# Transposing 13 tiles of x on TensorE and projecting 24 V units of the last head pair inside its own attention

**Profile.** How to read it: one execution, slowest core, us unless ns; L and a number is a source line. 1 busy time by engine, 2 the same in 40 slices (tenths; PEclk the granted TensorE clock), 3 DMA queues, 4 the chain that set the end, 5 groups by cost and what they waited for, 6 DMA issues and landing times.

```text
span 2764.6 us, 52209 instructions; the slowest of 8 cores (2736.5 to 2764.6 us)
## 1 busy us (share of the span) xinstructions
PE 2582.1 (93%) x17090; PEld 1495.9 (54%) x17090; DVE 1132.1 (41%) x2495; ACT 1293.5 (47%) x1841; POOL 56.7 (2%) x81
## 2 busy tenths in 40 slices
PE   0868789999999999999999999999999989999999
PEld 0323334446666666666666666666666644444444
DVE  5846567743333233233233233233233223544443
ACT  4735445541155555555555555555555575111110
POOL 0000000000000000000000000000000000000000
PEclk9989999999999999999999999999999999999999
DMA  9499999967452352352352352352322194434332
GB/s 301 124 208 236 199 224 238 250 152 171 148 120 74 110 125 76 108 124 76 109 123 75 110 123 76 108 124 78 115 70 77 32 224 122 129 109 121 109 98 76
DMA packets 325254, 364.14 MB, mean 132 GB/s; under 512 B 204160, under 2 KB 269712, under 8 KB 312720
## 3 DMA queue, kind: packets, MB, share of 16 engines
q1 hardware_dynamic: 266144, 293.63, 38.4%
q0 software_dynamic: 58864, 67.19, 13.0%
HBM read 276.96 MB, written 67.11 MB: 124 GB/s over the span
## 4 chain that ended last, share of the span: by engine, by line
PE 81%; DMA 7%; DVE 5%; issue 3%; ACT 2%; SPq 1%; DVEq 0%; POOL 0%; ACTq 0%; POOLq 0%
PE ps L493 23%; PE ps L490 16%; PE ps L533 9%; PE ps L518 8%; PE ps L571 8%; PE ps L585 8%; PE ps L454 7%; DMA xqTb<-xqb 4%; ACT Pt L711 2%; PE ps L507 1%; DMA s_y1own<-y1b 1%; DMA stage<-wfT 1%; DVE st_am L767 1%; DVE bn L759 1%; DVE wq L844 1%
## 5 line engine op out<-in xcount | busy, mean ns | idle before, releaser
L711 ACT ACTIVATE Pt<-ps,negc 128x512 bf16<-128x512 f32 (+3 forms) x1280 | 784.3, 624 | 658.1 <-PE ps L518 647.2
L490 PE MATMUL ps<-wv_sl,ylstr 128*128 128x256 bf16 x4096 | 604.9, 273 | 0.0
L493 PE MATMUL ps<-ylstr,wk_sl 128*128 128x512 bf16 x2048 | 565.9, 379 | 0.0
L454 PE MATMUL ps<-wq,xqTb 128*128 128x512 bf16 x1920 | 436.1, 391 | 63.5 <-DMA xqTb<-xqb 61.5
L533 PE MATMUL ps<-Vh,Pt 128*128 128x129 bf16 x4352 | 460.8, 222 | 34.9 <-ACT Pt L711 10.8
L533 PEld LDWEIGHTS ps<-Vh,Pt 128*128 128x128 bf16 x4352 | 339.2, 98 | 225.1 <-issue 81.9
L518 PE MATMUL ps<-Qt,Kt 128*128 128x512 bf16 (+3 forms) x1280 | 448.3, 351 | 0.3
L490 PEld LDWEIGHTS ps<-wv_sl,ylstr 128*128 128x128 bf16 x4096 | 380.8, 98 | 92.0
L454 PEld LDWEIGHTS ps<-wq,xqTb 128*128 128x128 bf16 x1920 | 191.6, 100 | 308.0 <-issue 95.8
L493 PE MATMUL ps<-ylstr,wq_sl 128*128 128x512 bf16 x1024 | 286.9, 379 | 0.0
L493 PEld LDWEIGHTS ps<-ylstr,wk_sl 128*128 128x128 bf16 x2048 | 185.3, 98 | 149.4
(11 more groups left out here) (99 smaller groups left out, 1677.0 us busy)
## 6 DMA issues: line engine op xcount, KB each, us to landing
ylstr<-s_ylT SPq DMA_DIRECT2D x64, 2048.0 KB, 8.3
xbuf<-x SPq DMA_DIRECT2D x29, 1024.0 KB, 7.5
stage<-wfT SPq DMA_DIRECT2D x16, 1024.0 KB, 31.8
s_y1own<-y1b POOLq DMA_DIRECT2D x16, 1024.0 KB, 13.5
s_ylT<-ylnT POOLq DMA_DIRECT2D x32, 512.0 KB, 8.6
ybuf<-s_y1own SPq DMA_DIRECT2D x16, 1024.0 KB, 5.0
y_out<-ybuf SPq DMA_DIRECT2D x16, 1024.0 KB, 4.6
wk_sl<-wkT POOLq DMA_DIRECT2D x8, 1024.0 KB, 17.6
```

Source lines behind the costliest of these rows:

```text
L454: mm = e.matmul(bank(n % 8), xqT_of(t)[:, ic, :], wq[:, ic, oc * 512:(oc + 1) * 512], start=(ic == 0), stop=(ic == NIC - 1))
L490: mm = e.matmul(pbank[n % 2][:, 0:256], ylstr[m % 3][:, j, ic, :], wsl[st]["v"][:, ic, :], start=(ic == 0), stop=(ic == NIC - 1))
L493: mm = e.matmul(pbank[n % 2], wsl[st][kind][:, ic, j * 128:(j + 1) * 128], ylstr[m % 3][:, :, ic, :], start=(ic == 0), stop=(ic == NIC - 1))
L711: a.activation(out=Pt[g % 4][:, off:512], in_=Sps[g % 3][:, off:512], func=AF.Exp, bias=negc[hg % 2][:, dc:dc + 1]).then_inc(a_exp, 1)
```

**Starting point.**

- time, median of 3 runs: 2775.13 us (lowest 2773.06)
- profiled execution, its own time: 2766.14 us
- its span (slowest core): 2764.6 us
- spans of the 8 cores: 2736.5 to 2764.6 us
- mean granted TensorE clock, slowest core: 0.983
- TensorE matmul busy: 2582.1 us (93%)
- ScalarE busy: 1293.5 us (47%)
- VectorE busy: 1132.1 us (41%)
- bytes moved: 364.14 MB, mean 132 GB/s
- chain that ended last, by engine: PE 81%, DMA 7%, DVE 5%, issue 3%, ACT 2%

**Reference program.**

```python
def ffn(x, weight):                       # weight: [2048, 2048]
    w_scale = max(mean(abs(weight)), 1e-6)
    w_quant = clip(round(weight / w_scale), -1, 1)          # ternary
    a_scale = max(abs(x), axis=-1)                          # per row
    x_quant = clip(round(x * 127 / a_scale), -127, 127)
    return (x_quant @ w_quant.T) * (w_scale * a_scale / 127)

def attn(x, wq, wk, wv, wo):              # 16 heads of 128, causal softmax
    q, k, v = heads(x @ wq.T), heads(x @ wk.T), heads(x @ wv.T)
    return join(softmax(causal(q @ k.T / sqrt(128))) @ v) @ wo.T

x = L0_attn_x                             # [4, 4096, 2048] float32
x = x + 0.5 * ffn(layernorm(x), L0_ffn_weight)
x = x + attn(layernorm(x), wq, wk, wv, wo)
x = x + 0.5 * ffn(layernorm(x), L0_ffn_weight)
```

**Patch.** Four things. (1) The quantised x of tiles 3 to 15 is transposed by TensorE in two halves of 8 blocks, in the middle of the FFN of the tile before, into two PSUM banks, and copied to SBUF by ScalarE; the FFN uses the other six banks in rotation. (2) In stage 1 the stores of y1 and of the transposed rows move from GpSimd's queue to SyncE's, and the stores of the ternary weight move from tiles 17 to 24 to tiles 4 to 11. (3) The V units of six of the eight row blocks of the last pair (24 units) become a batch of their own, put between the first 80 steps of the last pair's attention; their six blocks of 2 MB are streamed a second time for it. (4) The two weights of stage 3 are loaded in pieces, into buffers that come free at different times.

```diff
+def on_pe(t):
+    return 3 <= t < OWN
+def ffn_bank(n):
+    return n if n < 8 else n % 6
+LATE_V = (1, 5, 2, 6, 3, 7)
+BATCH = [[u for t5 in range(8) for u in units(t5)] for hg in range(NHG - 1)]
+BATCH.append([u for t5 in (0, 1, 2, 3, 5, 6, 7, 4) for u in units(t5, t5 not in LATE_V)])
+BATCH.append([("v", tc, t5) for t5 in LATE_V for tc in range(4)])
...
+def filled(g, s):
+    if g == NHG:
+        return min(N_FILL[g], (s + 1) * 12 // 5)
...
         @blk.sync
...
+            store_y1(0)
             for t in range(2, NT):
                 if t + 3 < NT:
                     load_x(t + 3)
-                if t + 1 < NT:
+                if t + 1 < NT and not on_pe(t + 1):
                     trans_x(t + 1)
+                if t - 1 < OWN:
+                    store_y1(t - 1)
                 if t == 2:
                     trans_y(0)
+                if t == 3:
+                    store_ylT(0)
+                if t >= 3:
+                    store_ylT(t - 2)
                 trans_y(t - 1)
-                if t >= 17 and t < 25:
+                if t >= 4 and t < 12:
...
                     y.dma_start(s_wq[c, :, :].rearrange("c p f -> p c f"), wq[:, c, :]).then_inc(l_wqst, 16)
...
+            y.wait_ge(p_u, UB[NHG])
+            y.wait_ge(p_nrm, NN * NHG)
+            load_wq(0, 0, 4)
+            load_wq(1, 4, 2)
+            m0 = SB[NHG]
+            load_stream(m0 + 3)
+            store_attn(NHG - 1, 0)
+            load_stream(m0 + 4)
+            load_stream(m0 + 5)
             store_attn(NHG - 1, 1)
+            y.wait_ge(p_u, UB[NHG + 1])
+            load_wq(2, 6, 8)
+            load_wq(3, 14, 2)
...
         @blk.gpsimd
...
-            g.dma_start(u2[:, :, :], woT.rearrange("(c p) o -> p c o", p=128)).then_inc(l_wo, 16)
+            for piece, c in ((0, slice(0, 12)), (1, slice(12, 16))):
+                g.dma_start(wo_piece[piece][:, :, :], woT.rearrange("(c p) o -> p c o", p=128)[:, c, :]).then_inc(l_wo, 16)
...
         @blk.tensor
...
+            def turn_x(t):
+                e.wait_ge(a_xq, t + 1)
+                for hf in range(2):
+                    if t == 3:
+                        e.wait_ge(v_y1, 8)
+                    else:
+                        e.wait_ge(a_tr, 2 * (t - 4) + hf + 1)
+                    for kk in range(8):
+                        ic = hf * 8 + kk
+                        mm = e.transpose(trb[hf][:, kk * 128:(kk + 1) * 128],
+                                         xqb[t % 2][:, ic * 128:(ic + 1) * 128], identb[:, :])
+                    mm.then_inc(p_tr, 1)
...
             for t in range(2, NT):
-                for oc in range(4):
-                    ffn_chunk(t, oc)
+                ffn_chunk(t, 0)
+                ffn_chunk(t, 1)
+                if on_pe(t + 1):
+                    turn_x(t + 1)
+                ffn_chunk(t, 2)
+                ffn_chunk(t, 3)
...
-                fill = projections(hg + 1) if hg + 1 < NHG else iter(())
+                fill = projections(hg + 1)
...
         @blk.scalar
...
+            def evac_x(t):
+                a.wait_ge(p_ffn, 4 * (t - 2) + 4)
+                for hf in range(2):
+                    a.wait_ge(p_tr, 2 * (t - 3) + hf + 1)
+                    a.copy(xqTb[t % 2][:, hf * 8:(hf + 1) * 8, :].rearrange("p c n -> p (c n)"), trb[hf]).then_inc(a_tr, 1)
...
                 sig2_of(t - 1)
                 yln_of(t - 1)
+                if on_pe(t + 1):
+                    evac_x(t + 1)
                 if t + 2 < NT:
                     xq_of(t + 2)
```

More of the change, by code:

```diff
@@ L30, with trx, units, uid @@
 MAGIC = 12582912.0
[L34 to L40, removed]
+def on_pe(t):
+    return 3 <= t < OWN
+def trx(t):
+    return 16 * sum(not on_pe(r) for r in range(t % 2, t + 1, 2))
+def ffn_bank(n):
+    return n if n < 8 else n % 6
+LATE_V = (1, 5, 2, 6, 3, 7)
+def units(t5, v=True):
+    return ([("k", 0, t5), ("k", 1, t5)] + ([("q", 0, t5), ("q", 1, t5)] if t5 < 4 else [])
+            + ([("v", tc, t5) for tc in range(4)] if v else []))
+BATCH = [[u for t5 in range(8) for u in units(t5)] for hg in range(NHG - 1)]
+BATCH.append([u for t5 in (0, 1, 2, 3, 5, 6, 7, 4) for u in units(t5, t5 not in LATE_V)])
+BATCH.append([("v", tc, t5) for t5 in LATE_V for tc in range(4)])
+UB = [sum(len(b) for b in BATCH[:g]) for g in range(len(BATCH) + 1)]
+NORMED = [[n for n, u in enumerate(b) if u[0] != "v"] for b in BATCH]
+NN = len(NORMED[0])
+STREAM = [list(dict.fromkeys(u[2] for u in b)) for b in BATCH]
+SB = [sum(len(b) for b in STREAM[:g]) for g in range(len(BATCH) + 1)]
+ALL_STREAM = [(g, t5) for g, b in enumerate(STREAM) for t5 in b]
+def uid(hg, unit):
+    g = hg if unit in BATCH[hg] else hg + 1
+    return UB[g] + BATCH[g].index(unit)
+def stream_end(m):
+    g, t5 = ALL_STREAM[m]
+    return UB[g] + max(n for n, u in enumerate(BATCH[g]) if u[2] == t5) + 1
 STEPS = [(qg, dc, side, k) for qg in range(4) for dc in range(2) for side in range(2) for k in range(4 * qg + 4)]
@@ L51, with unit_ends @@
 F_END = [4 * min(t + 3, OWN) + 4 * (t + 1) for t in range(OWN)]
-def unit_ends():
+def unit_ends(g):
     ends, n = [], 0
-    for u in range(NU):
-        n += 8 if UNITS[u][0] == "v" else 16
+    for u in range(len(BATCH[g])):
+        n += 8 if BATCH[g][u][0] == "v" else 16
         ends.append(n)
-        n += u - 2 in NORMED
+        n += u - 2 in NORMED[g]
     return ends, n
-UNIT_END, N_FILL = unit_ends()
+UNIT_END, N_FILL = zip(*(unit_ends(g) for g in range(len(BATCH))))
 GROUP_FILL = 8
[L68 to L74, removed]
+def filled(g, s):
+    if g == NHG:
+        return min(N_FILL[g], (s + 1) * 12 // 5)
+    n = sum(f <= s for f in FIRST)
+    return GROUP_FILL * n + (N_FILL[g] - GROUP_FILL * NG) * (s + 1) // NS
+DONE_AT = [[min(s for s in range(NS) if filled(g, s) >= end) for end in UNIT_END[g]] for g in range(len(BATCH))]
 def build():
@@ L150, in build @@
         a_xq = sem("a_xq")
+        a_tr = sem("a_tr")
         a_sq = sem("a_sq")
@@ L164, in build @@
         p_ffn = sem("p_ffn")
+        p_tr = sem("p_tr")
         p_u = sem("p_u")
@@ L235, in build @@
         chsc = [at(f"chsc{i}", 162 + i, [128, 512], BF16) for i in range(2)]
[L237 to L243, removed]
+        wo_piece = [at("wo_a", 0, [128, 12, D], BF16), at("wo_b", 152, [128, 4, D], BF16)]
+        wq_piece = [at(f"wq2_{i}", kb, [128, n, D], BF16) for i, (kb, n) in enumerate(((168, 4), (57, 2), (65, 8), (49, 2)))]
+        wo_row = [(p, i) for p, n in zip(wo_piece, (12, 4)) for i in range(n)]
+        wq_row = [(p, i) for p, n in zip(wq_piece, (4, 2, 8, 2)) for i in range(n)]
+        ybuf = [at(f"ybuf{i}", kb, [128, D]) for i, kb in enumerate((184, 192, 100, 108, 116))]
+        xmC = at("xmC", 124, [128, D])
+        xq2b = [at(f"xq2b{i}", 132 + 4 * i, [128, D], BF16) for i in range(2)]
+        xq2T = [at(f"xq2T{i}", 140 + 4 * i, [128, NIC, 128], BF16) for i in range(2)]
+        atb = [at(f"atb{i}", kb, [128, NIC, 128], BF16) for i, kb in enumerate((200, 148))]
         ps = ctx.enter_context(nc.psum_tensor("ps", [128, 4096], F32))
@@ L248, in bank @@
             return ps[:, i * 512:i * 512 + n]
+        trb = [bank(6).bitcast(BF16), bank(7).bitcast(BF16)]
         Sps = [bank(0), bank(1), bank(2)]
@@ L270, in trans_x @@
                 if t >= 3:
-                    y.wait_ge(p_ffn, 4 * max(t - 2, 1) + 4)
+                    y.wait_ge(p_ffn, 4 * (t - 2) + 4)
                 y.dma_start_transpose(out=xqT_of(t)[:, :, :], in_=xqb[t % 2][:, :]).then_inc(l_trx[t % 2], 16)
@@ L282, in load_stream @@
             def load_stream(m):
-                t5 = m % 8
+                g, t5 = ALL_STREAM[m]
                 if m < 8:
@@ L293, in load_stream @@
                 if m >= 3:
-                    y.wait_ge(p_u, NU * ((m - 3) // 8) + UIDX[("v", 3, (m - 3) % 8)] + 1)
+                    y.wait_ge(p_u, stream_end(m - 3))
                 y.dma_start(ylstr[m % 3].ap().rearrange("p q c n -> p q (c n)"),
@@ L305, in _, with store_ylT, store_y1 @@
             load_x(4)
+            def store_ylT(t):
+                y.wait_ge(l_tr[t % 2], 16 * (t // 2 + 1))
+                y.dma_start(s_ylT[t, :, :], ylnT[t % 2].ap().rearrange("p c n -> p (c n)")).then_inc(l_ylT[t % 2], 16)
+            def store_y1(t):
+                y.wait_ge(v_y1, 4 * t + 4)
+                y.dma_start(s_y1own[t, :, :], y1b[t % 2][:, :]).then_inc(l_y1st[t % 2], 16)
+            store_y1(0)
             for t in range(2, NT):
@@ L309, in _ @@
                     load_x(t + 3)
-                if t + 1 < NT:
+                if t + 1 < NT and not on_pe(t + 1):
                     trans_x(t + 1)
+                if t - 1 < OWN:
+                    store_y1(t - 1)
                 if t == 2:
                     trans_y(0)
+                if t == 3:
+                    store_ylT(0)
+                if t >= 3:
+                    store_ylT(t - 2)
                 trans_y(t - 1)
-                if t >= 17 and t < 25:
```

(137 more changed lines are left out.)

**Effect.** Faster: a run takes 0.68% less time than it did.

The changed kernel takes 2748.64 us (median; lowest 2744.01) beside 2774.1 us for the kernel before in the same rounds: ratio 0.9932, 95% interval 0.9913 to 0.9952. The profiled execution took 2749.39 us, its span is 2747.8 us. Executions in which one die ran at a lower clock are left out of the ratio but not of the two medians, so the ratio gives a gain of about 19 us where the medians are 25 us apart. The forecast was 69.

The account below looks back on a forecast made before the run. The prediction counted TensorE's work and waits, with DMA limiting stage 1 and ScalarE's exp pacing the last pair. From 2775 us it took 47 for stage 1 and 22 for the V units: 2706 us, 2670 to 2745 in eight of ten cases.

Parts of the forecast that it names:

- the growth of the last pair's attention: Last pair's attention: packing 42 us of V units into its first 80 steps overfills them, adding 12 to 26 us.
- the way to end slower: Last pair: 65 us of transfer stall TensorE; with stage 1 still DMA-bound, about 2800 us; over 2% slower 0.03.
- Stage 1, forecast 47 us: Stage 1: 47 us come back, of at most 69, when tiles 3 to 15 skip x's transposing DMA.
- TensorE stops waiting for the transposed x: Stage 1: waits for x's transposing DMA, 61.5 us in all, 56.4 idle between 120 and 400 us, mostly go.
- the transposes are cheap: Stage 1: 208 transposes of 128 columns on TensorE cost about 0.054 us each, 11 us in all.
- the x loads share SyncE's in-order queue: Stage 1: rows and y1 stores, sharing one in-order queue, still hold some tiles up; no size of its own.
- the moved stores: Stage 1: eight 1 MB weight stores move into a stretch with DMA engines at 1.06 to 1.14, limiting the gain.
- The pair before the last, forecast 42 us: Stage 2, attention of the pair before the last: moving 24 V units (384 matmuls) out takes 42 us off full TensorE.
- The net 22 us: Stage 2: about 22 us won by moving the V units, after the last pair's attention grows.
- Stage 3 kept its time: Stage 3: its time stays unchanged, at 442 us.

**Why the prediction was wrong on the time and in part right on stage 1.**

The time came out at 2748.6 us instead of the forecast 2706, outside the stated range of 2670 to 2745; it is 0.7% faster than before and not 2.5%.

**The main cause.** The 24 late V units need six blocks of 2 MB from memory, and the load of the output weight (16 MB read, cast to 8 MB) starts on another queue at the very moment when the last pair's attention begins. It took 65.6% of the DMA engines' time in the next 73 us; the blocks landed in 46.9 us in the median instead of 10.6, the one that was needed first in 65.3; its V unit waited 40.3 us, and with it the in-order TensorE. With that load alone held back until 16 of the 24 units were done, the wait vanished and the kernel took 2711.3 us, 0.978 of before. So this one wait cost 37 of the missing 43 us by the medians, or 42 of the missing 50 by the ratios to the kernel before (0.9932 against 0.9782). The 3 MB of the ternary weight ahead on the blocks' own queue added about 19 us to it (with them put behind the blocks, 21.4 us of waiting were left), but only beside the output weight: with that held back they did no harm.

**The step that failed** is one term of the sum, the growth of the last pair's attention: "so it grows by 12 to 26 us" counted only TensorE's own work and put the wait for the streamed blocks at nothing. It grew by 60.3 us: 40 of waiting, and 20 by the work, which the run with the weight held back shows by itself (132.1 us against 111.5). The mechanism was in the prediction, but as the way to end slower (65 us of transfer that stall TensorE), with 0.03 for a time over 2% slower, and not in the sum. The profile before spoke for more: the same weight load, with 8 MB of the ternary weight on SyncE's queue, kept the DMA at 0.91 in that very stretch, so any block asked for there had to share. What was missing was a look at a load's landing time there. The kernel before shows it: two 1 MB loads of y1 took 50.9 us in the median, ten times the median of all 16.

```profile
ybuf<-s_y1own SPq DMA_DIRECT2D x2, 1024.0 KB, 50.9
```

```profile
ybuf<-s_y1own SPq DMA_DIRECT2D x16, 1024.0 KB, 5.0
```

They stood behind the 8 MB on their own queue too, so this row is no clean price; but it speaks against putting the wait at nothing.

The Trainium skill, "DMA: Bandwidth & Descriptors", section "Queues, rings and completion order", says that each DMA engine goes round-robin between the queues that it has work for, packet by packet. This case's trace agrees in kind: the two queues moved packets and bytes of the same order side by side (1952 packets with 7.93 MB, and 2240 with 7.08 MB, from 2127 to 2200 us), though TensorE was waiting for the second alone.

**Stage 1, forecast 47 us, measured 38.7.** That TensorE stops waiting for the transposed x was right: 61.5 us went to 1.4, and the granted clock of the first half rose from between 0.83 and 0.93 to between 0.97 and 1.00. That the transposes are cheap was right: 0.89 us for 16, where 0.86 was estimated. Two things took some of it back. The first was named, but not priced: the x loads share SyncE's in-order queue with stores that wait for a transpose to land. The chain of the kernel after, early in stage 1 (start us, us, what):

```profile
136.00 12.73 DMA s_ylT<-ylnT
148.80 17.86 DMA ylnT<-y1ln
...
167.20 9.92 SPq L329
177.21 1.23 SPq L386
178.53 14.07 DMA xbuf<-x
192.70 2.48 DVE bn L860 x4
```

The load of x is issued at 178.53 us only because the queue stood before it: it waited until 166.7 us for a transpose to land, and then the issue of the next one took 9.92 us. VectorE reads that x at 192.70 us, and TensorE waits 8.0 us, until 203.3, for what VectorE does with it. In all TensorE is idle for 13 us of the 80 before 200 us. The second was not named: VectorE sets the pace once the transposes have ended, at 316 us:

```profile
310.40 2.48 DVE bn L860 x4
...
324.76 2.48 DVE bn L860 x4
...
339.13 2.48 DVE bn L860 x4
```

A tile's statistics start every 14.37 us, where the tile's matmuls take 13.81: VectorE's chain of statistics, maximum, rounding and PSUM reads, with ScalarE's steps between, is slightly longer than the FFN. Where nothing held it up it was so in the kernel before (254.03, 268.40, 282.78 us). On this core it cost one wait of 6.9 us, at 504 us, with a granted clock of 0.93 from 500 us on. Whether eight PSUM banks for the FFN instead of six would have covered these waits was not tried. And 11 to 20 us of stage 1's gain are not the transposes at all: with them given back to the DMA stage 1 still ended 20.3 us earlier than before by the slowest cores, 11.3 by the median core. The prediction had counted the moved stores as a load only, so that its 47 came near the measured 38.7 is in part luck.

**The pair before the last, forecast 42 us, measured 36.9** less. Why 5 us are missing is open. The late V units, without the wait, are worth 16 us by these two numbers (36.9 - 20.6), and 12 by the medians of the kernels with the output weight late and with the units undone (2711.3 and 2723.6 us; the intervals of their ratios overlap). The net 22 us was probably somewhat too much even apart from the wait. Stage 3 kept its time, as forecast, but that is 449.2 us before and 447.7 after, not 442.

**What to carry to other kernels.**

When work that needs loads is moved into an idle stretch, look first at what the DMA engines do there, and price a load by the landing time of a neighbour in that stretch, not by its bytes or by its median elsewhere (here 50.9 us where 5.0 is the median). The early prefetch on another queue cost 37 us or more here because an urgent block ran beside it; gate such a load behind the last urgent one and check that it still lands in time (here it landed 12 us before stage 3 asked for it). And a store that waits for a landing, put on an in-order queue, holds up the loads behind it, as the load of x at 178.5 us shows.

**What the runs showed of the hardware.**

- A 2 MB block of plain copy landed in 9.3 us (median) with 3 MB ahead of it on its own queue, and in 46.9 us (median, up to 65.3) with an 8 MB load with a cast on GpSimd's queue beside it as well; with the cast load and without the 3 MB it still took 35.7 to 48.9 us. Holding the cast load back did not lengthen it: its 6 MB piece landed in 49.7 us after its issue instead of 59.4.
- Per MB written the cast load took 1.9 times the engines' time of the other queue: 65.6% of 73 us for 7.93 MB, beside 30.8% for 7.08 MB.
- Sixteen transposes of 128 by 128 bf16 in a row took TensorE 0.89 us, 0.056 us each, by the chain (granted clock 1.00 from 300 to 400 us):

```profile
300.07 0.89 PE ps L539 x16
```

- Issuing one transposing DMA kept SyncE's queue busy for 9.92 us in stage 1 and 38.38 us in the last pair with the output weight late. Plain copies of 0.5 to 1 MB went out in 0.3 to 2.3 us each between 120 and 330 us of the kernel after; beside the output weight two blocks of 2 MB took 48.29 us to go out.
